# A vision block on one core: three input buffers for the local attention, four staging buffers for value maps, and loads moved in the window attention

## The chip, the core and the metric

The kernel runs on one NeuronCore of a Trainium2 chip, in one launch. Its time is the device time in microseconds; a version's figure is the median over repeated runs on one chip. The engines named here are TensorE (PE, with its weight loads as PEld), VectorE (DVE), ScalarE (ACT), GpSimd (POOL) and SyncE (SP). SP and ACT each also hand DMAs to a queue of their own ("SPq", "ACTq" in the profile), and an engine waits in order: what stands behind a waiting instruction on the same engine waits too.

## The reference

The input is x, 2 images of 256 channels by 56 x 56 pixels. Two residual layers follow, all in float32. Cut to what matters here:

```
x = x + window_attention(groupnorm(x))      # 8 heads of 32; each pixel looks at its 7x7 window,
                                            # softmax(k_centre . (q_window + rel)) times v_window
t = tokens(x)                               # 2 x 3136 tokens of 256
u = layernorm(t)
g = global_attention(u)                     # 8 heads, all tokens of an image
l = local_attention(u)                      # 4 heads of 64, window of 5 tokens, softmax, own q, k, v
t = t + transformer_rest(u, g, l)           # fusion, layer norms, feed-forward
t = t + mixture_of_experts(layernorm(t))    # top 2 of 8 experts
```

## The kernel before, in words

`build` runs the stages one after another; each is a block in which every engine has its own instruction list, and all engines meet at the block's end. Results pass between stages through DRAM scratch. The change touches four stages.

**Maps** (`project_maps`, from L159). For each image, TensorE makes groups in this order: 16 of padded query maps ("n", 8 chunks of 8 rows by 2 halves, L492), 16 of value maps ("v", L499), 14 of centre maps ("c"), then row and column scores ("h", "w"). Groups go round 6 PSUM banks. ScalarE and VectorE copy them out in turn (L236): n chunks to `gnstage`, two buffers, v groups to `gvstage`, two buffers of 124 x 2 x 256, the rest to `gc`, `growsc`, `gcolsc`. SP stores each buffer to `nmap` (L308) or `vmap` (L313) and the rest to `caug` (L320 to L328). A copy waits until the store two buffers back has landed (`wait_staging`, L271). SP's list for image 2 starts with its n stores. VectorE works out the statistics of image 2 between copies of image 1. GpSimd clears two buffers at the start and does nothing else.

**Window attention** (`window_attention`, from L519). 14 strips of 8 rows, each with 4 tiles by 2 head groups, so 112 steps. Per step TensorE makes scores (L650), VectorE the maxima (L752), ScalarE the exponentials (L726), TensorE transposes (L665) and weighs the values (L677), and VectorE normalises and adds into the residual `hxres` (L762 to L769). Strip buffers are double: `hcaug` (L594) and `hnaug`, whose upper rows are the padded query map (L596) and whose lower rows are one-hot positions, constant, loaded once per buffer and head (L720, 16 loads on ACT's queue, ahead of ScalarE's first exponential). VectorE and GpSimd first clear the rows that the loads do not fill. SP's order at the start: identity, strip 0, twelve value windows `hvwin` (L610), strip 1, the residuals of strips 0 and 1 (L602), then a loop.

**Token projections** (`token_projections`, from L791). 14 chunks of 448 tokens, two staging halves; SP stores nine results per chunk (L881), among them `lq`, `lk`, `lv` for the local attention, and waits at the end until all have landed.

**Local attention** (`local_attention`, from L1081). The same 14 chunks, four tiles of 112 queries each, 56 tiles. A chunk needs five loads: two of `lqb` (L1140), `lkb` (L1141), `lvb` (L1144, 116 overlapping key windows), `lmaskb` (L1145). Two input buffers. Per tile: scores (L1169), mask added (L1246), maximum, scaling, exponentials (L1219), transposes (L1178), values weighed (L1188), reciprocal (L1258), product into `lout` (L1262). SP, when the four tiles of chunk c are finished, stores them (L1154) and loads chunk c + 2 into the buffer that came free. The first and last two chunks are written out and the rest runs in a loop (`peeled`), with waits against register values. The first loads, and the constants on VectorE, are the stage's first work:

```
load(0, 0)
load(1, 1)
def body(i):
    for half in range(2):
        c = 2 * i + half
        ge(sp, (normed, (c + 1) * TPC), tick=tick)
        sp.dma_start(chan(sc["lo"])[:, :, bass.ds(c * CHUNK, CHUNK)], o[:, half, :, :]).then_inc(stored[half], 16)
        if unless_last(i, NI):
            load(c + 2, half)
```

## Time and profile before

| | |
|---|---|
| median of three runs | 4924.43 us (4918.21 to 4934.37) |
| profiled execution | 4918.25 us |
| its span, first to last instruction | 4916.5 us |
| PE busy | 4247.8 us (86%) |
| DVE busy | 3103.5 us (63%) |
| ACT busy | 2411.7 us (49%) |
| POOL busy | 486.3 us (10%) |

Times in the profile are microseconds from the span's start. A busy share is a mean over stages with different limits, so a stage is read from its own stretch: the maps run to about 285, the window attention to about 970, the projections to about 1244, the local attention to about 1572; the global attention and the rest follow, untouched. In a timeline row, "[20.58 <-DMA x]" means that the engine stood idle 20.58 us before it, and what released it; "x4" means four instructions in one row. A row of a DMA queue shows the time that the queue took to hand DMAs over, not their transfer. In a window's row come the stretch, its length, the busy time of PE, PEld, DVE, ACT and POOL, the granted clock of TensorE (1.00 is 2.4 GHz, 0.50 is 1.2 GHz), the mean busy share of the 16 DMA engines and GB/s.

### The profile page before, as it was taken

What the parts mean: (1) busy time and instruction counts of PE and PEld (TensorE: products, weight loads), DVE (VectorE), ACT (ScalarE), POOL (GpSimd) and SP (SyncE); (2) the same over time, 40 slices, a digit from 0 to 9 for tenths busy, and PEclk for the clock granted to TensorE, in tenths of its full rate; (3) what the DMA queues carried; (4) which work ended last, traced back from release to release, by engine and by line L of the source; (5) the groups of instructions that cost most, each with busy time, mean ns of one, the idle gap of its engine ahead of it and who ended that gap; (6) DMA issues with size and microseconds to landing.
All of it is one profiled execution on the core that took longest, in us unless ns stands there. A gap on an engine that the chain in (4) does not pass through costs nothing. (4 is left out here: it accounts for less than half of the span.)

```text
span 4916.5 us, 97539 instructions
## 1 busy us (share of the span) xinstructions
PE 4247.8 (86%) x34400; PEld 2493.6 (51%) x34400; DVE 3103.5 (63%) x5255; ACT 2411.7 (49%) x3724; POOL 486.3 (10%) x394
## 2 busy tenths in 40 slices
PE   6949889899454999999999999999998688874995
PEld 3537666656443444444444444455544344443994
DVE  3226656566555777777777777777774387874333
ACT  1114444455222455555555555555555366654662
POOL 0000000000000000000000000000000356632331
PEclk9979999999776899999999999999999899987996
DMA  3453444356334102020110202020001323214436
GB/s 124 119 118 74 94 88 87 89 172 210 104 99 104 37 39 57 30 57 31 49 46 31 57 30 58 30 57 39 30 31 41 104 83 101 89 45 138 126 92 188
DMA packets 290177, 392.84 MB, mean 80 GB/s; under 512 B 84755, under 2 KB 264783, under 8 KB 280946
## 3 DMA queue, kind: packets, MB, share of 16 engines
q1 hardware_dynamic: 265442, 290.29, 22.5%
q10 hardware_dynamic: 12592, 69.02, 3.4%
q0 software_dynamic: 11776, 28.14, 1.7%
q8 instruction: 290, 4.75, 0.4%
q14 instruction: 77, 0.63, 0.0%
HBM read 193.42 MB, written 193.85 MB: 79 GB/s over the span
## 5 line engine op out<-in xcount | busy, mean ns | idle before, releaser
L1524 ACT ACTIVATE kprob<-kscore 128x896 f32<-128x896 f32 x1400 | 1278.2, 917 | 948.4 <-PE kscore L1478 948.4
L1554 DVE TENSOR_REDUCE kpart<-kmps 128x1 f32<-128x448 f32 x2744 | 1580.5, 620 | 255.1 <-PE kmps L1462 248.3
L1488 PE MATMUL kacc<-kprob,kvs 128*64 128x448 f32 x5600 | 1303.9, 543 | 10.0 <-ACT kprob L1524 10.0
L1462 PE MATMUL kmps<-kks,kqs 96*64 96x448 f16 x5488 | 924.2, 359 | 27.1 <-DMA kvs<-scratch_gv 25.8
L1478 PE MATMUL kscore<-kqs,kks 97*64 97x448 f16 x5600 | 773.6, 354 | 14.1 <-DMA kqs<-kmt 7.8
L1462 PEld LDWEIGHTS kmps<-kks,kqs 96*64 96x64 f16 x5488 | 318.8, 109 | 504.6 <-DVE kpart L1554 213.9
L1478 PEld LDWEIGHTS kscore<-kqs,kks 97*64 97x64 f16 x5600 | 325.0, 110 | 455.7 <-issue 321.3
L1488 PEld LDWEIGHTS kacc<-kprob,kvs 128*64 128x64 f32 x5600 | 381.3, 137 | 239.8 <-ACT kprob L1524 103.3
L650 PE MATMUL hscore<-hnaug,hcaug 128*112 128x280 f32 x896 | 256.2, 429 | 96.4 <-DMA hnaug<-in_onehot_dram 46.8
L583 ACT COPY hprobT<-htps 100x448 f32<-100x448 f32 x224 | 109.2, 535 | 325.8 <-PE htps L665 325.7
L650 PEld LDWEIGHTS hscore<-hnaug,hcaug 128*112 128x112 f32 x896 | 155.7, 184 | 162.7 <-issue 100.8
L1572 DVE COPY kaccs<-kacc 128x448 f32<-128x448 f32 x56 | 35.0, 625 | 305.0 <-PE kacc L1488 305.0
L752 DVE TENSOR_REDUCE hnmax<-hscore 112x2 f32<-112x560 f32 x224 | 157.0, 737 | 79.1 <-PE hscore L650 78.8
L665 PE MATMUL htps<-hident,hprob 112*100 112x112 f32 (+1 forms) x1344 | 173.2, 267 | 38.4 <-ACT hprobT L583 35.7
L726 ACT ACTIVATE hprob<-hscore,hnmax 112x280 f32<-112x280 f32 x448 | 186.5, 513 | 19.3 <-DVE hnmax L752 19.3
L1169 PE MATMUL lscore<-lkb,lqb 128*112 128x116 f32 x448 | 75.2, 325 | 131.9 <-DMA lmaskb<-in_lmask_dram 131.9
L665 PEld LDWEIGHTS htps<-hident,hprob 112*100 112x100 f32 (+1 forms) x1344 | 139.3, 129 | 81.7 <-issue 64.6
L1219 ACT ACTIVATE lprob<-lsm,lbias 112x116 f32<-112x116 f32 x224 | 69.3, 379 | 225.0 <-DVE lbias L1253 225.0
L1445 POOL DMA_DIRECT2D scratch_grden<-krden x16 | 8.3, 521 | 1607.0 <-DVE krden L1577 1604.5
L2491 DVE COPY exs<-etps 128x1024 f16<-128x1024 f16 x56 | 38.7, 691 | 201.3 <-PE etps L2386 201.3
L2416 PE MATMUL eops<-ew,ehs 128*128 x1344 | 165.8, 276 | 0.0
L1929 PE MATMUL mps<-matt,mwc 128*128 128x448 f16 x672 | 141.7, 370 | 22.7 <-DMA mtiles<-in_tiles_dram 20.2
(266 smaller groups left out, 5359.6 us busy)
## 6 DMA issues: line engine op xcount, KB each, us to landing
scratch_xrows<-kfill ACTq DMA_DIRECT2D x56, 1040.0 KB, 3.9
ext<-scratch_xrows SPq DMA_DIRECT2D x56, 260.0 KB, 3.1
hcaug<-scratch_caug SPq DMA_DIRECT2D x28, 462.0 KB
cy<-scratch_yrows SPq DMA_DIRECT2D x28, 448.0 KB, 12.5
hnaug<-scratch_nmap SPq DMA_DIRECT2D x28, 434.0 KB
hvwin<-scratch_vmap SPq DMA_DIRECT2D x112, 100.0 KB
kqs<-scratch_gq SPq DMA_DIRECT2D x48, 196.0 KB, 5.9
kks<-scratch_gk SPq DMA_DIRECT2D x24, 392.0 KB, 7.5
```

The lines of the kernel that those rows point to most:

```text
L583: return copy(probT[0:NK[b0], g, heads[0]:heads[-1] + 1, b0:b0 + nb, :], tps[(k + g) % 2][0:NK[b0], 0:4 * TILE].rearrange("p (h b q) -> p ...
L650: last = nc.tensor.matmul(score[0:TILE, h, 0:NKEY], caug[half][g][:, h, x, :], naug[half][g][:, h, :, x * TCOLS:x * TCOLS + WCOLS], start= ...
L665: last = nc.tensor.transpose(bank[0:NK[b], c:c + TILE], prob[:, p, h, K0[b]:K0[b] + NK[b]], ident[0:TILE, 0:TILE])
L726: nc.scalar.activation(prob[:, g, h, :], score[0:TILE, h, 0:NKEY], ACT.Exp, bias=nmax[:, g, h:h + 1]).then_inc(expd, 1)
L752: nc.vector.tensor_reduce(nmax[:, g, 2 * j:2 * j + 2], score[0:TILE, 2 * j:2 * j + 2, 0:NKEY], AX.X, ALU.max, negate=True).then_inc(maxed, 1)
L1462: last = nc.tensor.matmul(mps[h * QT:(h + 1) * QT, m % NMB, 0:CHUNK], qs[target][0:SPLIT, chunk, h, j * QT:(j + 1) * QT], ks[target][0:SPL ...
L1478: ins = nc.tensor.matmul(score[c:c + QT, kt % 2, h, 0:CHUNK], ks[s][:, h, first_key(kt) + c:first_key(kt) + c + QT], qs[s][:, qc, h, :], s ...
L1488: ins = nc.tensor.matmul(acc[at:at + 2 * HD, 0:CHUNK], vs[s][:, kt, h, :, :].rearrange("p a d -> p (a d)"), prob[:, kt % NPB, h, :], start ...
L1524: nc.scalar.activation(prob[:, kt % NPB, :, :], score[:, kt % 2, :, 0:CHUNK], ACT.Exp, scale=float(HD) ** -0.5).then_inc(expd, 1)
L1554: nc.vector.tensor_reduce(part[:, j, kc:kc + 1], mps[:, m % NMB, 0:CHUNK], AX.X, ALU.max).then_inc(reduced, 1)
L1929: last = nc.tensor.matmul(bank, w[:, wp, k, m * P:(m + 1) * P], data[:, xp, k, :], start=k + part == 0, stop=not more and k == tiles - 1 a ...
L2416: last = nc.tensor.matmul(out, hs[:, n % NH, hp, j, s * P:(s + 1) * P], w2[:, wp, bass.ds(e, 1), j * C:(j + 1) * C].rearrange("p e n -> p ...
```

## The change

In the maps, `gvstage` gets four buffers instead of two, and the work buffer `bdwide` now lies in `gc`, so the first centre copies wait for the step that consumes it. The strip buffers `hnaug0` are allocated outside both stages: GpSimd clears them at the start of the maps, and SP, ahead of image 2's first query-map store, loads their eight one-hots and the query map of strip 0. In the window attention ACT's queue loads the first twelve value windows and the eight one-hots of `hnaug1`; SP loads strip 0's score maps, the residual of strip 0, strip 1, the residual of strip 1. In the local attention the inputs have three buffers, allocated ahead of the projections; GpSimd sets the constants during the projections; SP loads the identity and chunks 0 to 2 ahead of the projections' last two chunks' stores, and no longer waits there for the stores to land, which SP does first in the local attention. That stage is written out without a loop. The diff, cut to its core:

```
@@ project_maps @@
+    NVB = 4
-        vstage = sb("gvstage", [VTILE, 2, 2, C])
+        vstage = sb("gvstage", [VTILE, NVB, 2, C])
-        bdwide = sb("gbdwide", [P, NHG, WCOLS, HPG, WIDE])
+        wide_size = NHG * WCOLS * HPG * WIDE
+        bdwide = (cmap[:, :, :, :, :, :].rearrange("p k s t r c -> p (k s t r c)")[:, 0:wide_size]
+                  .rearrange("p (g r h c) -> p g r h c", g=NHG, r=WCOLS, h=HPG))
...
-            if kind == "v" and b * NVG + s >= 2:
-                eng.wait_ge(vstored[s % 2], 16 * ((b * NVG + s) // 2))
+            if kind == "v" and b * NVG + s >= NVB:
+                eng.wait_ge(vstored[s % NVB], 16 * ((b * NVG + s) // NVB))
+            if b == 0 and i in (c_start, c_start + 1):
+                eng.wait_ge(step, 10)
...
+                    if b == 1:
+                        sp.wait_ge(padded, NHG)
+                        for g in range(NHG):
+                            load_onehots(nc, io, sp, naug0, g, ld_h)
+                        for half in nstored:
+                            sp.wait_ge(half, 16 * NCH // 2)
+                        load_window_maps(nc, sc, sp, naug0, 0, ld_s)
                     for s in range(NCH):
...
+def load_window_maps(nc, sc, eng, naugs, u, done):
+    img, strip = divmod(u, STRIPS)
+    for g in range(NHG):
+        eng.dma_start(naugs[g][0:HD, :, :, :].rearrange("p h a b -> p h (a b)"),
+                      sc["nmap"][img, g * P:(g + 1) * P, strip * SROWS * WP:strip * SROWS * WP + WIN].rearrange("(h p) n -> p h n", p=HD)).then_inc(done, 16)
+def load_onehots(nc, io, eng, naugs, g, done):
+    for h in range(HPG):
+        eng.dma_start(naugs[g][HD:AUG, h, :, :].rearrange("p a b -> p (a b)"), io["onehot"]).then_inc(done, 16)
@@ window_attention, SP @@
                 load_strip(0)
-                for m in range(NV):
-                    load_values(m)
+                load_res(0)
                 load_strip(1)
-                for u in range(2):
-                    load_res(u)
+                load_res(1)
@@ window_attention, ScalarE @@
-                for x in range(2):
-                    for g in range(NHG):
-                        a.wait_ge(padded[x][g], 1)
-                        for h in range(HPG):
-                            a.dma_start(naug[x][g][HD:AUG, h, :, :].rearrange("p a b -> p (a b)"), io["onehot"]).then_inc(ld_h[x], 16)
+                for m in range(NV):
+                    load_values(a, m)
+                for g in range(NHG):
+                    a.wait_ge(padded[1][g], 1)
+                    load_onehots(nc, io, a, naug[1], g, ld_h[1])
@@ token projections, SP @@
-                peeled(sp, NI, body)
+                body(0)
+                with sp.Fori(1, NI - 1) as i:
+                    body(i)
+                sp.dma_start(inputs[4][:, :], io["ident"]).then_inc(l_ld_w, 16)
+                sp.wait_ge(zeroed, 64)
                 for half in range(2):
-                    sp.wait_ge(stored[half], 16 * NSTORE * NI)
-                sp.wait_ge(zeroed, 64)
+                    sp.wait_ge(stored[half], 16 * NSTORE * 2)
+                for c in range(LBUF):
+                    load_local(nc, io, sc, sp, inputs, l_ld, c)
+                body(NI - 1)
+            @block.gpsimd
+            def _(g):
+                nc.gpsimd.memset(inputs[5][:, :], 1.0).then_inc(l_consts, 1)
+                for x in range(2):
+                    g.wait_ge(l_consts, x + 1)
+                    nc.gpsimd.memset(inputs[0][(1 - x) * LHD:(2 - x) * LHD, :, x, :, :], 0.0).then_inc(l_consts, 1)
@@ local attention, SP @@
-                peeled(sp, NI, body)
+                for half in range(2):
+                    sp.wait_ge(p_stored[half], 16 * 9 * NI)
+                for c in range(NCHUNK):
+                    sp.wait_ge(normed, (c + 1) * TPC)
+                    sp.dma_start(chan(sc["lo"])[:, :, c * CHUNK:(c + 1) * CHUNK], o[:, c % 2, :, :]).then_inc(stored[c % 2], 16)
+                    if c + LBUF < NCHUNK:
+                        load_local(nc, io, sc, sp, inputs, ld, c + LBUF)
@@ local attention, TensorE; VectorE and ScalarE likewise @@
-                peeled(t, NI, body)
-                weigh(NCHUNK * TPC - 1, 1, TPC - 1)
+                scores(0)
+                for n in range(NT):
+                    if n + 1 < NT:
+                        scores(n + 1)
+                    transposes(n)
+                    if n:
+                        weigh(n - 1)
+                weigh(NT - 1)
```

## Rows read from the trace of the kernel before

**Rows 1.** Waits of the local attention, 1240 to 1575 us: us in total, times, longest
```profile
PE lscore L1169 <- DMA lmaskb<-in_lmask_dram: 131.9, 13, 26.1
```

**Rows 2.** Timeline of the local attention: start, us, engine, line, operation, [idle before <- releaser]
```profile
1259.39 3.40 PE L1169 MATMUL lscore<-lkb,lqb 128*112 128x116 f32 x16 [26.14 <-DMA lmaskb<-in_lmask_dram]
...
1270.72 0.39 DVE L1262 TENSOR_TENSOR lout<-lacc,lrden 128x224 f32<-128x224 f32 x1
...
1287.82 0.39 DVE L1262 TENSOR_TENSOR lout<-lacc,lrden 128x224 f32<-128x224 f32 x1
...
1569.22 0.39 DVE L1262 TENSOR_TENSOR lout<-lacc,lrden 128x224 f32<-128x224 f32 x1
```

**Rows 3.** Timeline of the local attention: the loads of one chunk and who waited
```profile
1282.05 1.27 SPq L1140 DMA_DIRECT2D lqb<-scratch_lq  x2
...
1294.15 1.89 PE L1169 MATMUL lscore<-lkb,lqb 128*112 128x116 f32 x8 [8.26 <-DMA lmaskb<-in_lmask_dram]
```

**Rows 4.** Timeline of the value maps of image 2, ScalarE and VectorE copies into staging
```profile
182.83 0.59 ACT L236 COPY gvstage<-gps 124x512 f32<-124x512 f32 x1 [2.51 <-PE gps L499]
...
189.41 0.59 ACT L236 COPY gvstage<-gps 124x512 f32<-124x512 f32 x1 [6.00 <-DMA scratch_vmap<-gvstage]
...
192.05 0.69 DVE L236 COPY gvstage<-gps 124x512 f32<-124x512 f32 x1 [6.80 <-DMA scratch_vmap<-gvstage]
...
231.91 0.42 DVE L236 COPY gvstage<-gps 124x256 f32<-124x256 f32 x1 [5.56 <-DMA scratch_vmap<-gvstage]
```

**Rows 5.** Window in the value maps of image 2: busy by engine, PEclk, DMA share, GB/s
```profile
184.00:229.00 45.00, 36.42 (x127) 24.48 (x125) 4.84 (x7) 3.52 (x6) 0.00 (x0) 0.89 0.26 75
```

**Rows 6.** Timeline at the start of the window attention, DMA queues, ScalarE and VectorE
```profile
285.35 0.84 SPq L612 DMA_DIRECT2D hident<-in_ident_dram  x1
...
289.91 42.79 ACTq L720 DMA_DIRECT2D hnaug<-in_onehot_dram  x16
...
292.17 44.89 SPq L610 DMA_DIRECT2D hvwin<-scratch_vmap  x12
...
332.73 1.28 ACT L726 ACT_TABLE_LOAD   x1 [74.61 <-issue]
...
344.57 1.67 ACT L726 ACTIVATE hprob<-hscore,hnmax 112x280 f32<-112x280 f32 x4
...
350.61 1.67 SPq L596 DMA_DIRECT2D hnaug<-scratch_nmap  x1
...
368.06 0.28 DVE L769 TENSOR_TENSOR hxres<-hxres,hatt 128x112 f32<-128x112 f32 x1 [20.58 <-DMA hxres<-in_x_dram]
...
369.08 1.65 ACT L726 ACTIVATE hprob<-hscore,hnmax 112x280 f32<-112x280 f32 x4 [19.32 <-DVE hnmax L752]
```

**Rows 7.** Timeline of SP's queue from the projections' last chunks to the local attention
```profile
1207.13 1.08 SPq L881 DMA_DIRECT2D scratch_lv<-ivst  x1
...
1252.93 8.18 SPq L1145 DMA_DIRECT2D lmaskb<-in_lmask_dram  x1
```

**Rows 8.** Windows: the last stores of the projections, the end of the first loads
```profile
1234.00:1244.00 10.00, 0.00 (x0) 0.00 (x0) 0.00 (x0) 0.00 (x0) 0.00 (x0) 0.70 0.87 275
...
1266.00:1268.00 2.00, 2.00 (x14) 1.72 (x15) 1.19 (x2) 0.03 (x1) 0.00 (x0) 0.50 0.14 48
```

**Rows 9.** Timeline: query-map products of image 1, staging copies of image 2
```profile
22.89 27.76 PE L492 MATMUL gps<-gxpad,gwq 128*128 128x496 f32 x64 [4.80 <-DVE gxpad L377]
...
156.98 0.57 ACT L236 COPY gnstage<-gps 128x496 f32<-128x496 f32 x1 [23.70 <-PE gps L492]
...
166.31 0.67 DVE L236 COPY gnstage<-gps 128x496 f32<-128x496 f32 x1 [3.67 <-DMA scratch_nmap<-gnstage]
```

**Rows 10.** Timeline of TensorE in the local attention, one tile at 1.2 GHz
```profile
1264.99 1.76 PE L1169 MATMUL lscore<-lkb,lqb 128*112 128x116 f32 x8
...
1268.59 0.49 PE L1188 MATMUL lacc<-lprobT,lones 116*64 116x112 f32 x4
```

**Rows 11.** Waits of the window attention, 370 to 970 us
```profile
PE hscore L650 <- issue: 26.9, 10, 3.9
```

More of the change, by code:

```diff
@@ L577, in steps, with load_values @@
                 yield i * (2 * STEPS) + j, j // STEPS, j % STEPS // NHG, j % NHG
+        def load_values(eng, m):
+            u, x = divmod(m, TILES)
+            img, strip = divmod(u, STRIPS)
+            for b, (r0, nr) in enumerate(KBLK):
+                rows = sc["vmap"][img, (strip * SROWS + r0) * WP + x * TCOLS:(strip * SROWS + r0) * WP + x * TCOLS + 1, :]
+                src = bass.AP(rows.tensor, rows.offset, [[WP * C, nr], [C, WCOLS], [1, C]])
+                eng.dma_start(vwin[0:nr * WCOLS, m % NV, b, :], src).then_inc(ld_v[m % NV], 16)
         def copy_transposed(eng, copy, n, g, k):
@@ L788, in _, with load_local, project_tokens @@
                 finish(U * STEPS - 1, NI - 1, 1, TILES - 1, 1)
+LBUF = 3
 def token_projections(nc, io, sc):
+    with ExitStack() as ctx:
+        sb = lambda n, s, d=F32: ctx.enter_context(nc.sbuf_tensor(n, s, d))
+        sem = lambda n: ctx.enter_context(nc.semaphore(n))
+        q = sb("lqb", [P, LBUF, 2, CT, CHUNK])
+        k = sb("lkb", [P, LBUF, CT, CHUNK + 2 * HALF])
+        val = sb("lvb", [LKEY, LBUF, TPC, C])
+        mask = sb("lmaskb", [TILE, LBUF, TPC, LKEY])
+        ident = sb("lident", [P, P])
+        ones = sb("lones", [P, LHD])
+        inputs = (q, k, val, mask, ident, ones)
+        ld_w, ld, consts = sem("l_ld_w"), [sem(f"l_ld{i}") for i in range(LBUF)], sem("l_consts")
+        stored, zeroed = [sem(f"i_stored{i}") for i in range(2)], sem("i_zeroed")
+        project_tokens(nc, io, sc, inputs, ld_w, ld, consts, stored, zeroed)
+        attend_locally(nc, io, sc, inputs, ld_w, ld, consts, stored, zeroed)
+def load_local(nc, io, sc, sp, inputs, ld, c):
+    q, k, val, mask = inputs[:4]
+    x = c % LBUF
+    for h in range(2):
+        rows = slice(h * LHD, (h + 1) * LHD)
+        sp.dma_start(q[rows, x, h, :, :], chan(sc["lq"])[rows, :, c * CHUNK:(c + 1) * CHUNK]).then_inc(ld[x], 16)
+    sp.dma_start(k[:, x, :, :], chan(sc["lk"])[:, :, c * CHUNK:(c + 1) * CHUNK + 2 * HALF]).then_inc(ld[x], 16)
+    rows = sc["lv"][c * CHUNK:(c + 1) * CHUNK + 2 * HALF, :]
+    windows = bass.AP(rows.tensor, rows.offset, [[C, LKEY], [TILE * C, TPC], [1, C]])
+    sp.dma_start(val[:, x, :, :], windows).then_inc(ld[x], 16)
+    sp.dma_start(mask[:, x, :, :], io["lmask"][c]).then_inc(ld[x], 16)
+def project_tokens(nc, io, sc, inputs, l_ld_w, l_ld, l_consts, stored, zeroed):
     with ExitStack() as ctx:
@@ L829, in token_projections @@
         ev_a, ev_d = sem("i_ev_act"), sem("i_ev_dve")
-        stored = [sem(f"i_stored{i}") for i in range(2)]
-        zeroed = sem("i_zeroed")
         tick = sem("i_tick")
@@ L1118, in local_attention @@
         order = [(h % 2) * 2 + h // 2 for h in range(LHEADS)]
-        def steps(i):
-            for j in range(STEPS):
-                yield i * STEPS + j, j // TPC, j % TPC
-        def before(n, half, tile, i):
-            if tile:
-                return [(n - 1, half, tile - 1, i)]
-            if half:
-                return [(n - 1, 0, TPC - 1, i)]
-            return [] if isinstance(i, int) and i == 0 else [(n - 1, 1, TPC - 1, i - 1)]
+        NT = NCHUNK * TPC
         with nc.Block() as block:
@@ L1180, in transposes, with weigh @@
                     last.then_inc(t_done, 1)
-                def weigh(n, half, tile):
+                def weigh(n):
+                    c, tile = divmod(n, TPC)
                     ge(t, (t_out, n + 1),
@@ L1186, in weigh @@
                         at = h % 2 * LHD
-                        for part, w in ((0, val[:, half, tile, h * LHD:(h + 1) * LHD]), (1, ones[0:LKEY, :])):
+                        for part, w in ((0, val[:, c % LBUF, tile, h * LHD:(h + 1) * LHD]), (1, ones[0:LKEY, :])):
                             last = nc.tensor.matmul(acc[at:at + LHD, tile % 2, part, h // 2 * TILE:(h // 2 + 1) * TILE], w,
```

163 lines of the change are left out of this document (57 added, 106 removed).

## The prediction, made blind

> **What bounds the kernel now.** I read the per-line waits first, then the timeline of each place that the diff touches, then windows of DMA share. The stages run one after another with a common end, so what is saved in one stage is saved in the whole, unless it returns at a stage's border.
>
> The local attention loses most: TensorE stood 131.9 us before its score products, waiting for the last load of a chunk [rows 1]. With both first chunks loaded, VectorE finishes tiles at an even pace: from 1270.72 to 1287.82 are five tiles, 3.42 us each [rows 2]. All 56 tiles take from 1270.72 to 1569.22, 5.43 us each: between chunks the pace breaks. The reason is the buffer: SP can ask for chunk c+2 only when chunk c is finished, at 1282.05, and its data is usable at 1294.15, 12.1 us later [rows 3]; TensorE has run out of tiles before that.
>
> The value maps wait for their staging buffers. In image 2 the first copy starts at 182.83 and the last at 231.91, 49.1 us for 16 groups, nearly every one released by a store [rows 4], while the DMA engines are busy 0.26 and move 75 GB/s [rows 5].
>
> The window attention starts badly. ScalarE's queue hands over 16 one-hot loads for 42.8 us and is free for its first exponential at 332.73 only; VectorE then waits 20.58 us for the residual, which SP asks for behind twelve value windows and strip 1 [rows 6].
>
> **The change part by part.**
>
> Local attention, three buffers, straight-line code. A chunk's load now has two chunks' compute, 8 x 3.42 = 27.4 us, to land, against 12.1 us [rows 2, 3]. I cost it as hidden; what is late next is VectorE itself. The first finished tile to the last should be 55 x 3.42 = 188.1 us instead of 298.5 [rows 2]: **-110.4 us**. If tiles ran at 5.43 nothing would be won; the nearest row is the five-tile stretch, so I take 3.42. No row shows a better pace, so this end is also the best; the pace of TensorE at its low clock, the other end, is a rival below. The constants (ones, the zero halves of q) go from VectorE to GpSimd in the projections, where GpSimd has nothing to do: nothing.
>
> End of the projections. SP now issues 16 DMAs (identity, three chunks of five) ahead of the last two chunks' 18 stores. It gets there at 1208.2 [rows 7]. Two such loads, the local attention's first work after 1244, kept the DMA engines busy to about 1267 [rows 8], 11 us each, and SP was held on the last DMA until 1261.11 [rows 7], 6 us before the end. Three take 33 us; SP is free at about 1208 + 33 - 6 = 1235. The 18 stores queued behind it want some 19 us: a chunk's nine, less the first, keep the DMA engines 0.87 busy for the ten us from 1234 to 1244 [rows 8]. Compute isn't held, since both staging halves were stored two chunks ago. SP issues the last store at about 1235 + 6 + 19 - 3 = 1257 and the stage ends there, for the wait for landing has moved into the next stage, on SP alone. With data present the first scores start at about 1258 instead of 1259.39 [rows 2]: **-1.4 us**. Ends: SP not held at all, -18; SP held until everything landed, +6. I stay near the middle, as two loads did hold SP.
>
> Value maps, four staging buffers. The first store's buffer is free 6.58 us after its copy began (182.83 to 189.41), the second 2.64 us later [rows 4]: alone a store takes 6 us, behind another 2.64. With two buffers each waits for its own round trip, 3.27 us per group. With four the stores stand in line, and the last copy waits for store 11 instead of 13: 6.58 + 11 x 2.64 = 35.6 instead of 49.1 us, **-13.5 us in each image, -27 in all**. Bounds: 2.64 is the best that two in line show; if the rate stays 3.27, only the two extra buffers count, 6.58 + 11 x 3.27 = 42.6, -6.5 per image. I take 2.64, as it is the direct reading.
> The share of 0.26 [rows 5] looks like a quarter of the DMA engines full all the time, which would speak for 3.27. The Trainium skill, DMA: Bandwidth & Descriptors, "Why a DMA increments its semaphore by 16 and not by 1", says that a transfer issued from SP or ACT uses the largest number of engines up to 16 that divides the slowest dimension of both sides; for these 124 rows that is 4. It gives the first rival; share and rule agree, the 2.64 does not quite.
>
> Position buffers filled during the maps. SP takes eight of the 16 one-hot loads and two window loads ahead of image 2's first query-map store, behind image 1's last score-map stores. The staging that it empties is free at 166.31 [rows 9]. 16 one-hots took 42.79 us [rows 6], 2.67 each, so eight put 21.4 us in front of it; the window loads I give 0.6. TensorE fills six banks meanwhile: it makes a group in 1.73 us (27.76 by 16), the first is copied at 156.98, so it needs the bank of group 5 again at 156.98 + 9 x 1.73 = 172.6 and has had it at 166.9: 5.7 us are covered. 21.4 + 0.6 - 5.7, **+16 us.** Ends: the rate was measured with twelve value windows beside it, so 1.6 each and +8; no cover and slow window loads, +24. The two extra GpSimd clears lie in image 1, where it is idle. The weights now lying in the map buffer cost a wait that VectorE's program order has met already.
>
> Start of the window attention. ACT hands over twelve value windows (moved from SP) and eight one-hots; SP identity, two map loads, the residual, strip 1 and the second residual. 16 one-hots and twelve windows took 47.2 us (289.91 to 337.06); less eight one-hots (21.4) is 25.8. Strip 1 took 15.2 (337.1 to 352.3) [rows 6] and now rides beside; I charge two thirds, 10: ScalarE is free 36 us after the stage starts, against 47.4 (332.73 from 285.35, the stage's first DMA): -11.4. The residual stall goes: between the exponentials of 344.57 and of 369.08 ScalarE stood 19.32 us behind it: -19.3 [rows 6]. **-30.7 us.** Ends: ScalarE as late as before, -19.3; no charge for strip 1, -41. Strip 1 itself is needed only eight steps after strip 0, so its own lateness is covered.
>
> Sum: -110.4 - 1.4 - 27 + 16 - 30.7 = -153.5 us. The profiled execution took 4918.25 us (span 4916.5), which would become 4764.8; it lies 6.2 below the median of 4924.43 of the three runs, and the forecast is for a median: **4771**. About 0.3% (15 us) can be told from no change.
>
> **The rivals.**
>
> Stores at 3.27 us. The stores use a quarter of the DMA engines, and these are full already (share 0.26 [rows 5]); against it stands 2.64 [rows 4]. The gain is 13 instead of 27: 4785.
>
> TensorE becomes the bound of the local attention. In the low-clock tile its work runs from 1264.99 to 1269.08, 4.1 us [rows 10], longer than VectorE's 3.42. The window from 1266 to 1268 shows the 1.2 GHz level (0.50 [rows 8]), and TensorE is not full at 3.42 us. If it stayed there: 56 x (4.1 - 3.42) = +38 us, 4809. Against: five tiles in a row ran at 3.42 [rows 2], although TensorE had been at the low level shortly before [rows 10].
>
> Slower: straight-line code isn't supplied in time. The local attention goes from a loop to 56 tiles written out. TensorE's stalls for "issue" in the window attention were ten of 2.7 us in the mean, the longest 3.9 [rows 11]. One of 2.7 per tile, 56 x 2.7 = 151, is about the point where all is lost; at 3.9 it is 218 us and the kernel takes 4771 + 218 = 4989. Against: the written-out tiles of chunks 0 and 1 already run at 3.42 [rows 2].
>
> The change does not do what it says, if loads with three buffers still land late because a chunk's transfers fill the chunk: 12.1 of 13.7 us leave 1.6 [rows 2, 3]. At 15 us a chunk it is 14 x 1.3 = +18, 4789.
>
> **How the numbers follow.** Forecast as costed 0.57; stores at 3.27, 0.15; TensorE's low clock, wholly or in part, 0.15; transfers filling the chunk 0.09; code supply 0.02; other losses that bring it back to no change 0.02. Low end: the favourable ends of the two starts (about -10 and -17) and of the stall (-9) will not all come, so 4738. High end: TensorE's rival with a worse projection end and stall, 4822. Faster 0.96, same 0.02, slower 0.02.
>
> **What would show it.** Right: the wait of rows 1 nearly gone, finished tiles 3.4 us apart through all 14 chunks; value copies 2.6 us apart once staging is full; a stop of about 16 us on TensorE early in image 2's query maps; first exponential some 36 us after its stage starts, no residual wait; SP's projection stores ending near 1257 less the shift. Wrong: tiles at 4 us, waits for the chunk loads, copies still 3.3 us apart, or ScalarE held by its queue past 47 us.

## The result, and the profile after

The changed kernel takes **4781.15 us** (median of 4 executions, 4774.23 to 4786.0) against 4929.0 (4 executions, 4918.21 to 4934.37) of the kernel before: ratio 0.9702, 95% interval 0.9679 to 0.9724, 147.9 us less. Its profiled execution took 4781.55 us, its span 4779.9 us.

The stages still run one after another, so the first thing to read is where each begins. In the timeline of the changed kernel these are the first load of the window attention, of the projections, the first score product of the local attention and the first load of the global attention:

```profile
289.14 0.76 SPq L641 DMA_DIRECT2D hident<-in_ident_dram  x1
...
943.27 0.89 SPq L918 DMA_DIRECT2D ixin<-scratch_x  x2
...
1229.36 3.41 PE L1211 MATMUL lscore<-lkb,lqb 128*112 128x116 f32 x16 [24.36 <-PEq L914]
...
1425.82 0.84 SPq L1410 DMA_DIRECT2D kqs<-scratch_gq  x2
```

Before, two of these stand in [rows 6] and [rows 2]; the other two, from the timeline of the kernel before:

```profile
970.00 0.89 SPq L861 DMA_DIRECT2D ixin<-scratch_x  x2
...
1572.69 0.85 SPq L1387 DMA_DIRECT2D kqs<-scratch_gq  x2
```

The differences give the account by stage, in us:

| from, to | before | after | moved | predicted |
|---|---|---|---|---|
| start to window attention | 285.35 | 289.14 | +3.8 | -11.0 |
| window attention | 684.65 | 654.13 | -30.5 | -30.7 |
| projections to first local scores | 289.39 | 286.09 | -3.3 | -1.4 |
| local attention | 313.30 | 196.46 | -116.8 | -110.4 |
| global attention to the end (untouched) | 3343.8 | 3354.1 | +10.3 | 0 |

Up to the global attention 146.9 us are gained, close to the difference of the medians, 147.9. The last row is no sign of a cost: from the last local tile to the end, identical work took 3347.3 us in the profile before (the fastest of its four executions), 3357.6 after, and in the experiments below from 3351.2 to 3362.3, with no order in them. One profiled execution says nothing about 10 us there.

Stages that the change touches scatter too, as profiles of the experiments with the same code in a stage show. The window attention of the changed kernel took 648.8 to 665.6 us in six profiles, that of the kernel before 684.65 and 679.5. The maps, up to the next stage's first load, took 287.5 to 294.5 us in five, against 285.35 and 287.0. The local tiles are steady: 180.9 to 182.3 us from the first to the last in seven. So -116.8 is firm, and +3.8 and -30.5 hold to some 10 us only.

**Local attention.** The tile row (durations min/median/max, first and last start) and the window of it, with VectorE as the third pair of figures and the granted clock behind POOL's:

```profile
L1296 DVE TENSOR_TENSOR lout<-lacc,lrden x56: 391/391/393, 1240.8 to 1422.3; 128x224 f32<-128x224 f32 x56
...
1260.00:1380.00 120.00, 91.62 (x1009) 74.65 (x1010) 116.25 (x181) 60.10 (x183) 0.00 (x0) 1.00 0.55 157
```

The tiles run from 1240.8 to 1422.3, 181.5 us or 3.30 us each, against 5.43 [rows 2]. The wait of [rows 1] is gone: VectorE is busy 116.25 of 120 us, TensorE has its 2.4 GHz level, and the loads take 0.55 of the DMA engines' time beside it.

**End of the projections.** SP's queue in the changed kernel (the second number is the time of issuing):

```profile
1189.64 9.74 SPq L850 DMA_DIRECT2D lmaskb<-in_lmask_dram  x1
...
1201.78 8.19 SPq L850 DMA_DIRECT2D lmaskb<-in_lmask_dram  x1
...
1210.02 0.43 SPq L938 DMA_DIRECT2D scratch_xl<-ixl  x1
...
1227.45 1.31 SPq L938 DMA_DIRECT2D scratch_lv<-ivst  x1
```

SP is held on the mask rows of the second and third chunk and gets to the last 18 stores at 1210.02; the first scores start when it has issued the last of them, at 1228.76, TensorE having stood 24.36 us.

**The maps.** ScalarE, VectorE, TensorE and SP's queue in image 2 (chunks 1 and 2 of the query maps are copied from 151.07, chunk 3 waits; value copies from 197.80):

```profile
151.07 0.57 ACT L256 COPY gnstage<-gps 128x496 f32<-128x496 f32 x1 [23.71 <-PE gps L524]
...
154.08 7.93 SPq L172 DMA_DIRECT2D hnaug<-in_onehot_dram  x8
...
165.11 31.95 SPq L337 DMA_DIRECT2D scratch_nmap<-gnstage  x8
183.63 0.57 ACT L256 COPY gnstage<-gps 128x496 f32<-128x496 f32 x1 [28.66 <-DMA scratch_nmap<-gnstage]
...
184.26 11.78 PE L524 MATMUL gps<-gxpad,gwq 128*128 128x496 f32 x24 [18.25 <-ACT gnstage L256]
...
197.80 0.58 ACT L256 COPY gvstage<-gps 124x512 f32<-124x512 f32 x1 [2.51 <-PE gps L531]
...
204.71 0.58 ACT L256 COPY gvstage<-gps 124x512 f32<-124x512 f32 x1 [2.87 <-PE gps L531]
207.76 0.69 DVE L256 COPY gvstage<-gps 124x512 f32<-124x512 f32 x1 [4.09 <-DMA scratch_vmap<-gvstage]
211.46 0.58 ACT L256 COPY gvstage<-gps 124x512 f32<-124x512 f32 x1 [6.17 <-DMA scratch_vmap<-gvstage]
...
235.61 0.42 DVE L256 COPY gvstage<-gps 124x256 f32<-124x256 f32 x1 [4.72 <-DMA scratch_vmap<-gvstage]
```

The windows of the same stretch (the last three figures: granted clock, DMA share, GB/s):

```profile
168.00:173.00 5.00, 0.00 (x0) 0.00 (x0) 0.00 (x0) 0.00 (x0) 0.00 (x0) 0.56 0.92 256
173.00:178.00 5.00, 0.00 (x0) 0.00 (x0) 0.00 (x0) 0.00 (x0) 0.00 (x0) 0.50 0.13 51
...
183.00:198.00 15.00, 13.74 (x34) 7.47 (x35) 3.92 (x6) 3.53 (x7) 0.00 (x0) 0.80 0.48 182
198.00:236.00 38.00, 33.84 (x135) 24.50 (x134) 5.23 (x9) 5.89 (x11) 0.00 (x0) 1.00 0.28 92
```

The same store in the kernel before, with the staging free at 166.31 [rows 9]:

```profile
160.03 22.05 SPq L308 DMA_DIRECT2D scratch_nmap<-gnstage  x8
```

Counted from the first query-map copy (156.98 before, 151.07 after), SP issued its first store after 3.05 us before and after 14.04 now, as it hands over eight one-hots and two window maps first: 11.0 us. The staging then came free 6.3 us after that issue before, and 18.5 us now (165.11 to 183.63): another 12.2 us, in the DMA engines. There the share falls from 0.92 to 0.13 at about 173 us and stays, while every compute engine is idle: most of the data has passed, and what is left goes through few engines. The Trainium skill, DMA: Bandwidth & Descriptors, "Why a DMA increments its semaphore by 16 and not by 1", says that a transfer issued from SP or ACT uses the largest number of engines up to 16 that divides the slowest dimension of both sides; a one-hot has 34 rows, which makes 2 of 16. The 0.13 agrees with it.

**Start of the window attention.** ScalarE's queue and VectorE:

```profile
289.14 28.96 ACTq L615 DMA_DIRECT2D hvwin<-scratch_vmap  x12
...
309.62 0.74 DVE L779 TENSOR_REDUCE hnmax<-hscore 112x2 f32<-112x560 f32 x1 [12.84 <-PE hscore L677]
...
318.14 13.70 ACTq L172 DMA_DIRECT2D hnaug<-in_onehot_dram  x8
331.87 1.28 ACT L753 ACT_TABLE_LOAD   x1 [70.06 <-issue]
...
346.73 0.28 DVE L796 TENSOR_TENSOR hxres<-hxres,hatt 128x112 f32<-128x112 f32 x1
...
348.79 1.66 ACT L753 ACTIVATE hprob<-hscore,hnmax 112x280 f32<-112x280 f32 x4
```

The first maxima are taken at 309.62, but ScalarE is issuing loads until 331.84, 42.7 us after the stage began. The first add to the residual has no wait any more.

### The profile page after: what moved, and what is told of

It reads as the page before. It is cut to its first block and busy times, and to the rows that moved or that the text cites. A ratio compares the mean times of both kernels' runs of the same rounds, so it can differ in the third digit from the quotient of the medians.

```text
span 4779.9 us, 97206 instructions
## 1 busy us (share of the span) xinstructions
PE 4219.4 (88%) x34400; PEld 2481.5 (52%) x34400; DVE 3094.6 (65%) x5251; ACT 2409.5 (50%) x3724; POOL 496.7 (10%) x398
## 3 DMA queue, kind: packets, MB, share of 16 engines
q1 hardware_dynamic: 264554, 290.09, 22.7%
## 5 line engine op out<-in xcount | busy, mean ns | idle before, releaser
L1485 PE MATMUL kmps<-kks,kqs 96*64 96x448 f16 x5488 | 926.9, 358 | 27.8 <-DMA kvs<-scratch_gv 26.5
L753 ACT ACTIVATE hprob<-hscore,hnmax 112x280 f32<-112x280 f32 x448 | 186.2, 513 | 0.0
L2421 PE MATMUL ehps<-exs,ew 128*128 128x256 f16 x1344 | 158.4, 275 | 4.1 <-DVE ew L2525 2.2
L1952 PE MATMUL mps<-matt,mwc 128*128 128x448 f16 x672 | 141.1, 368 | 23.2 <-DMA mtiles<-in_tiles_dram 20.4
L2170 DVE RECIPROCAL mstd<-mstd 128x448 f32<-128x448 f32 x42 | 123.9, 2950 | 57.0 <-ACT mstd L2079 57.0
```

The source lines that it names most:

```text
L753: nc.scalar.activation(prob[:, g, h, :], score[0:TILE, h, 0:NKEY], ACT.Exp, bias=nmax[:, g, h:h + 1]).then_inc(expd, 1)
L1485: last = nc.tensor.matmul(mps[h * QT:(h + 1) * QT, m % NMB, 0:CHUNK], qs[target][0:SPLIT, chunk, h, j * QT:(j + 1) * QT], ks[target][0:SPL ...
L1952: last = nc.tensor.matmul(bank, w[:, wp, k, m * P:(m + 1) * P], data[:, xp, k, :], start=k + part == 0, stop=not more and k == tiles - 1 a ...
L2421: last = nc.tensor.matmul(hps[:, n % 2, j // 2, j % 2 * SLOTS:(j % 2 + 1) * SLOTS], w1[:, wp, bass.ds(e, 1), k * HID + j * P:k * HID + (j ...
```

## The experiments

All runs change the changed kernel unless it is said otherwise; the medians stand against 4781.15. Where an expectation speaks of key maps, it means the maps of `nstage`, the query maps of the text above.

**1. Two input buffers.** What brought the local attention's gain: the third buffer, or the order written out and the early loads?

```diff
-LBUF = 3
+LBUF = 2
```

> The changed kernel with two input buffers for the local attention instead of three; the order written out and the loads ahead of the projections' end stay. Theory (the third buffer is what removes the wait): a chunk is four tiles of 3.30 us, 13.2 us; with two buffers the load of chunk c+2 can be issued only when chunk c is normed, about a tile after chunk c+1 began, so some 10 us are left for a store and five loads that land some 12 us after their issue or later. The wait per chunk comes back at 5 to 10 us, 12 times: the local attention takes 245 to 300 us instead of 181.5 and the kernel 4845 to 4900. Rival (the order written out and the first loads were the gain, the transfers land in time with two buffers too): 181 to 195 us, the kernel 4780 to 4795.

Measured: **4881.73 us** (4880.46 to 4882.85). Waits of the local attention, 1232 to 1530 us (total, times, longest), its tile row and its first scores:

```profile
PE lscore L1211 <- DMA lmaskb<-in_lmask_dram: 106.3, 12, 9.8
...
L1296 DVE TENSOR_TENSOR lout<-lacc,lrden x56: 391/391/393, 1230.6 to 1527.1; 128x224 f32<-128x224 f32 x56
...
1219.51 3.41 PE L1211 MATMUL lscore<-lkb,lqb 128*112 128x116 f32 x16 [13.24 <-PEq L914]
```

The local attention takes 296.5 us, all but the 298.5 of before, and the load wait is back, about 9 us per chunk. Without the third buffer the gain is gone; the written-out code by itself carries next to none. Three buffers with the loop kept were not run. A by-product: with one chunk less to load ahead of the last stores the first scores come at 1219.51, 10 us earlier than with three.

**2. The local part alone.** The kernel before with only the projections' and local attention's part of the change.

```diff
 # maps and window attention as in the kernel before
+LBUF = 3, load_local, project_tokens, attend_locally
```

> The kernel before with the local attention's part of the change alone: three buffers, order written out, three chunks loaded ahead of the projections' last stores; maps and window attention as before. Theory (stages stand one after another, so the parts add up): local attention 117 us shorter as in the changed kernel, the projections' end 1 to 3 us earlier, so 4926 - 119 = 4807 (4801 to 4813), and the rest of the change is worth 26. Rival (the rest of the change is worth nothing or more than 35 us, because the local part gives or takes something at the border): under 4790 or over 4815.

Measured: **4808.9 us** (4797.49 to 4810.15), ratio to the kernel before 0.9749 (0.9735 to 0.9764). Its tile row:

```profile
L1269 DVE TENSOR_TENSOR lout<-lacc,lrden x56: 390/391/392, 1265.3 to 1447.4; 128x224 f32<-128x224 f32 x56
```

182.1 us, as in the changed kernel. 118.6 us less than its kernel before are this part (120.1 in the account by stage); 27.8 us lie between it and the changed kernel (26.7 in the account), so the parts add up.

**3. One-hots behind image 1's value stores.** Do the position loads cost by themselves or by their place?

```diff
                     for s in range(NVG):
                         ... value-map store ...
+                    if b == 0:
+                        ... load_onehots, load_window_maps ...
-                    if b == 1:
-                        ... load_onehots, load_window_maps ...
                     for s in range(NCH):
```

> The changed kernel with the eight one-hot loads and the two window-map loads moved from in front of image 2's key-map stores to behind image 1's value-map stores, ahead of image 1's stores of c, row and column terms; nothing else. Theory (these loads sit on the path only because image 2's first stores stand behind them): the 26.9 and 28.7 us waits of image 2's third key-map copy go, its first value copy comes about 21 us earlier, the maps end at about 263 us instead of 283.8 and the kernel takes about 4760. Rival (they only move their delay: image 1's c, row and column stores stand behind them now, end 10 to 20 us later and hold image 2's stores in their turn): maps end 275 to 290, the kernel 4772 to 4788.

Measured: **4756.49 us** (4750.64 to 4759.74). The last row of the maps, the column scores:

```profile
L267 DVE TENSOR_TENSOR gcolsc<-gps,gcmask x32: 561/562/565, 125.9 to 260.0; 80x392 f32<-80x392 f32 x32
```

The maps' last instruction starts at 260.0 instead of 283.8. The same ten loads show no cost here: image 1's value stores are all issued, and what stands behind them, the stores of the centre maps, is waited for by nobody until image 2's centre maps. Theory held.

**4. Two and eight staging buffers for the value maps.**

```diff
-    NVB = 4
+    NVB = 2   # and, as another run, 8
```

> The changed kernel with two staging buffers for the value maps instead of four, nothing else. Theory (each of the two images gains by the buffers what its copies show): image 2's value copies take 49 us again instead of 37.8 (+11), image 1's map stage ends 5.9 us later, the kernel takes about 4798 (+17). Rival (the gain of the buffers is lost behind them, as in image 1, where 4 of 10 us did not reach the end of the stage, and the stores end when they end): +0 to +8, 4781 to 4789.

Measured: **4808.43 us** (4785.67 to 4818.35), above both; the maps end at 306.5, 22.7 us later:

```profile
L267 DVE TENSOR_TENSOR gcolsc<-gps,gcmask x32: 561/562/566, 137.4 to 306.5; 80x392 f32<-80x392 f32 x32
```

Image 1 accounts for 8.5 of them and image 2's value copies for 14.4. So I had set the buffers' worth too low here. The five executions lie 33 us apart, and the profiled one is the slowest.

> The changed kernel with eight staging buffers for the value maps instead of four, nothing else. Theory (a copy waits only for the store that held its buffer, stores come 2.65 us apart and unhindered copies 1.73 us apart): four fewer stores are waited for, 4 x 2.65 = 10.6 us an image, so image 2's value copies take about 27 us instead of 37.8 and the maps end near 263 us; kernel 4757 to 4765. Rival (the stores end when they end, and what stands behind them in SyncE's queue, the stores of the c maps, waits for them): the copies are shorter but the maps' end moves by under 6 us, 4775 to 4783.

Measured: **4759.72 us** (4753.81 to 4768.06); the maps end at 263.5:

```profile
L267 DVE TENSOR_TENSOR gcolsc<-gps,gcmask x32: 561/562/565, 113.7 to 263.5; 80x392 f32<-80x392 f32 x32
```

The theory held in its sum; image 1 gives 15 and image 2's copies 8.5 us, of which 3.4 go again, mostly behind the copies (50.8 us from the last one to the maps' last instruction, against 48.2). Image 1 gives more than four stores, as TensorE no longer pauses there: its clock is 1.00 from 54 to 93 us, against 0.87 with four buffers.

**5. The residual's order.**

```diff
                 load_strip(0)
-                load_res(0)
                 load_strip(1)
+                load_res(0)
                 load_res(1)
```

> The changed kernel with both residual loads of the window attention behind the loads of strip 2, as in the kernel before; the value windows stay on ScalarE's queue. Theory (with the value windows gone from its queue SyncE has issued everything within 12 us, so the order of the residual is worth nothing): the first adds to the residual find it there, the stage starts within 1 us as before, the kernel takes 4779 to 4784. Rival (the order carries the 19 to 20 us that went from the window attention's start): the add waits for its load 15 to 20 us again, 4796 to 4801.

Measured: **4782.76 us** (4774.5 to 4789.85). SP's queue and the first add:

```profile
296.97 0.94 SPq L639 DMA_DIRECT2D hxres<-in_x_dram  x2
...
342.98 0.28 DVE L796 TENSOR_TENSOR hxres<-hxres,hatt 128x112 f32<-128x112 f32 x1
```

Even behind both strips the residual is asked for at 296.97 and is there. Once the value windows have left SP's queue, "residual loaded first" is worth nothing that shows.

**6. ScalarE's queue free.** The value windows and strip 2's one-hots on SP, behind the first residual.

```diff
                 load_res(0)
+                for m in range(NV):
+                    load_values(sp, m)
                 load_strip(1)
                 load_res(1)
+                ... load_onehots(nc, io, sp, naug[1], g, ld_h[1]) ...
@@ ScalarE @@
-                for m in range(NV):
-                    load_values(a, m)
-                ... load_onehots(nc, io, a, naug[1], g, ld_h[1]) ...
```

> The changed kernel with ScalarE's queue empty at the window attention's start: the twelve value windows go to SyncE's queue behind the first residual load, the eight one-hots for strip 2 behind everything there. Theory (the first exponentials stand behind 42.7 us of DMA issues of ScalarE while their scores are ready at 309.6 and 311.5 us): the exponentials begin at 311 to 314 us after 289 us of maps instead of 333.2, the rest of the first steps follows, about -20 us, the kernel 4757 to 4767. Rival (the DMA engines, at a share of 1.00 from 300 to 310 us, are the limit, and the first value windows now come late): the first weighing or the first add waits for its load, gain under 5 us, 4776 to 4786.

Measured: **4762.21 us** (4756.38 to 4766.26). The stage starts at 294.54 in this profile:

```profile
294.54 1.28 ACT L752 ACT_TABLE_LOAD   x1 [27.32 <-PEq L306]
...
307.11 0.88 ACT L752 ACTIVATE hprob<-hscore,hnmax 112x280 f32<-112x280 f32 x2 [11.29 <-DVE hnmax L778]
...
350.54 4.07 PE L681 MATMUL hscore<-hnaug,hcaug 128*112 128x280 f32 x8 [7.53 <-DMA hnaug<-in_onehot_dram]
```

The exponentials begin 12.6 us after the stage, not 44: 31 us, more than I expected. About a third is given back at strip 2, whose one-hots are now last in SP's queue: TensorE waits 7.53 us for them and then makes eight products in 4.07 us at a granted clock of 0.50, where it takes 2.14 at full clock. The total is that of the theory, by another path. With the residual ahead of the windows on one queue there is no residual wait; in the kernel before it stood behind them and was waited for [rows 6]. That the order matters once the windows are on SP is the likely reading, but no run changes it alone.

This run and experiments 8 to 10, which are built on it, leave out SP's wait until strip 2's buffers have been cleared. Here the clearing ends at 302.2 us and the one-hots are issued from 312.78; a kernel for use needs the wait.

**7. One local chunk ahead of the last stores.** The by-product of experiment 1, used.

```diff
-                for c in range(LBUF):
-                    load_local(nc, io, sc, sp, inputs, l_ld, c)
+                load_local(nc, io, sc, sp, inputs, l_ld, 0)
                 body(NI - 1)
@@ local attention, SP, first @@
+                for c in range(1, LBUF):
+                    load_local(nc, io, sc, sp, inputs, ld, c)
```

> The changed kernel with only local chunk 1 loaded ahead of the projections' last stores; chunks 2 and 3 of the three buffers are loaded as the first work of the local attention's queue. Theory (the loads of chunks 2 and 3, 22.7 us of issues in SyncE's queue, hold the last eighteen stores and so the end of the projections; TensorE was done at 1205 us and waited 24 us): the last store leaves at about 1208 us, the first scores come 18 to 21 us earlier, chunk 2's load lands within 13 us of four tiles or is late by 5 us at most; kernel 4760 to 4770. Rival (the loads only move: chunk 2 and 3 are then late by what was gained): the first tiles of chunks 2 and 3 wait 15 to 20 us together, 4776 to 4785.

Measured: **4764.17 us** (4754.28 to 4773.0). The one chunk that is waited for from 1205 to 1400 us (TensorE's weight load; its product shows the same wait), and the tile row:

```profile
PEld lscore L1212 <- DMA lmaskb<-in_lmask_dram: 4.7, 1, 4.7
...
L1297 DVE TENSOR_TENSOR lout<-lacc,lrden x56: 390/391/392, 1228.5 to 1414.7; 128x224 f32<-128x224 f32 x56
```

From the end of the twelfth chunk's stores to the first scores are 32 us instead of 50, and the tiles take 186.2 instead of 181.5: 13 us by these rows, 17.0 by the medians. The gain stays; the second chunk is late once, by 4.7 us.

**8. The four together.** Experiments 3, 6, 7 and eight staging buffers.

> The changed kernel with four edits together: one-hots and window maps behind image 1's value stores (alone 4756.5), ScalarE's queue empty at the window attention's start, eight staging buffers for the value maps, one local chunk loaded ahead of the projections' end. Theory (the four stand at different places of one chain of stages and add up): -24.6 - 20 - 20 - 14, about 4702. Rival (two of them take the same wait, above all the first and the third, which both hang on SyncE's queue and the DMA engines in the maps): 4720 to 4745.

Measured: **4708.72 us** (4698.9 to 4732.38), ratio to the kernel before 0.9568 (0.954 to 0.9597). That beats both kernels, and against the changed one it keeps 72 of the 82 us that the four brought singly. SP's queue, and the waits from 130 to 205 us:

```profile
93.53 11.79 SPq L172 DMA_DIRECT2D hnaug<-in_onehot_dram  x8
...
134.96 13.84 SPq L357 DMA_DIRECT2D scratch_caug<-gcolsc  x8
148.90 19.38 SPq L330 DMA_DIRECT2D scratch_nmap<-gnstage  x8
...
ACT gnstage L256 <- DMA scratch_nmap<-gnstage: 18.9, 4, 15.7
```

The rival's time was not reached, but the missing ten lie where it put them: the maps' last instruction starts at 249.2, 34.6 us earlier than in the changed kernel, where experiment 3 and eight buffers singly gave 23.8 and 20.3. With eight buffers image 2 begins 13 us earlier than in experiment 3 (VectorE's first query-map copy at 136.84 against 149.74), and now the one-hots do delay something: SP reaches the first query-map store at 148.90, and a copy waits 15.7 us for it, where it waited 5.5 in experiment 3.

**9. Half of the one-hots in each image.** On top of experiment 8.

```diff
+                    sp.wait_ge(padded, NHG)
+                    load_onehots(nc, io, sp, naug0, b, ld_h)
                     if b == 0:
-                        ... both halves of the one-hots ...
```

> The combined kernel (one-hots early, ScalarE's queue free, eight staging buffers, one local chunk early; 4708.7) with the eight one-hot loads cut in two: four stand behind image 1's value stores, four behind image 2's. Theory (such a load costs time only where a store that somebody waits for stands behind it; behind image 2's value stores SyncE waits for the c copies anyway): image 2's third key-map copy waits about 8 us instead of 15.7, the maps end at 242 to 244 us instead of 249.2, kernel 4701 to 4705. Rival (the four in image 2 hold the last stores of the maps and so the window attention's start by what is won): 4706 to 4712.

Measured: **4707.85 us** (4690.43 to 4709.08). Its rows of column scores and tiles:

```profile
L267 DVE TENSOR_TENSOR gcolsc<-gps,gcmask x32: 561/562/566, 112.8 to 241.0; 80x392 f32<-80x392 f32 x32
...
L1295 DVE TENSOR_TENSOR lout<-lacc,lrden x56: 390/391/392, 1155.9 to 1343.9; 128x224 f32<-128x224 f32 x56
```

The maps end at 241.0 instead of 249.2 and the last local tile is 11.6 us earlier than in experiment 8, as the theory says; the medians are equal, and the kernel's time lies in the rival's range. The untouched rest took 3362.3 us in this profile and 3351.2 in that one. The whole time can't tell the two apart; the rows of the maps can.

**10. One-hots ahead of everything.** On top of experiment 8.

```diff
+                sp.wait_ge(padded, NHG)
+                ... load_onehots for both halves ...
                 for b in range(IMGS):
-                    ... load_onehots behind image 1's value stores ...
```

> The combined kernel with the eight one-hot loads ahead of everything that loops over the images: issued from about 17 us, when GpSimd has cleared the buffers and the DMA engines stand idle until 22.7 us. Theory (the gap of 5 us and the low use after it take half of their 21 us; the rest delays image 1's first key-map stores by 5 to 10 us, for which image 2's are 8 to 9 us earlier): 4700 to 4710, no clear difference. Rival (they run beside the image's load on engines of their own and cost nothing): maps end at 240 to 242, kernel 4699 to 4702; other rival (image 1's first stores wait for all of them): 4715 to 4725.

Measured: **4713.6 us** (4707.68 to 4714.59), and the maps end at 254.1:

```profile
L267 DVE TENSOR_TENSOR gcolsc<-gps,gcmask x32: 561/562/565, 126.0 to 254.1; 80x392 f32<-80x392 f32 x32
```

None of the three expectations: image 1 is 13 us later (column scores from 126.0 against 113.0 in experiment 8), more than the 5 to 10 that I gave, and image 2 wins back 8. By the maps' rows the place is 4.9 us worse than behind image 1's value stores; the whole times overlap.

**11. Another order at the window attention's start.** On top of experiment 9, against the wait that experiment 6 left (8.11 us in experiment 9).

```diff
-                ... value windows of all six tiles, strip 2, strip 2's one-hots ...
+                ... value windows of tiles 1 and 2, strip 2's one-hots, strip 2, value windows of tiles 3 to 6 ...
```

> The split kernel (4707.9) with another order in SyncE's queue at the window attention's start: strip 1's maps, its residual, value windows of tiles 1 and 2, then strip 2's eight one-hots, maps and residual, and only then the value windows of tiles 3 to 6. Theory (strip 2's scores wait 8.1 us for their one-hots and restart at 1.2 GHz, since these are last in the queue while value windows of tiles that come 20 us later stand ahead of them): the wait goes, no other comes, 8 to 11 us less, 4697 to 4701. Rival (the value windows of tile 3 now stand behind the one-hots on the same DMA engines and are late in their turn by as much): 4705 to 4712.

Measured: **4717.21 us** (4705.61 to 4720.71); the waits from 255 to 400 us:

```profile
PE hacc L710 <- DMA hvwin<-scratch_vmap: 8.8, 1, 8.8
```

The rival's mechanism held: strip 2 no longer waits, and tile 3 waits 8.8 us for its value window. By the tenth step the stage is 1.7 us behind experiment 9 (64.9 us after its start against 63.2). The rest of the 9 us comes later in the stage, at a granted clock of 0.96 against 0.97, and lies within the scatter of that stage, so it is not shown to come from the order. This order only picked another load to be late.

## Why the prediction came out as it did

It said 4771 (4738 to 4822); measured were 4781.15. Direction, size and most steps held, but one of its terms failed: **the maps**, forecast at -27 + 16 = -11 and measured at +3.8. The local attention was mis-sized the other way by 6.4 us. That the total came within about 10 us is in part luck, as these misses have opposite signs.

- **Local attention, -110.4.** Measured -116.8. The mechanism held and experiment 1 shows it: two buffers bring the wait back. The size was off because 3.42 us per tile is the mean of five gaps, of which four were 3.31 or 3.32 and one 3.84. The second tile in the trace of the kernel before, 3.32 us behind the first [rows 2]:

```profile
1274.04 0.39 DVE L1262 TENSOR_TENSOR lout<-lacc,lrden 128x224 f32<-128x224 f32 x1
```

  In the long gap, from 1277.35 to 1281.19, TensorE had fallen back to a granted clock of 0.50 (from 1276 to 1279). So the sentence that no row shows a better pace was wrong: single gaps showed the 3.30 that the changed kernel keeps. The rivals on TensorE's low clock, on code supply and on loads that fill the chunk fell: clock 1.00, waits of TensorE for "issue" of 0.6 us in all between 1232 and 1425 us, and no load wait.
- **End of the projections, -1.4.** Held: -1.3 from the end of the twelfth chunk's stores (51.2 us before, 49.9 after) and -3.3 for the whole stage. What the text treated as given, three chunks ahead of 18 stores, was the cost: with one chunk, in experiment 7, the first scores come 18 us earlier, which is the favourable end that the prediction gave.
- **Value maps, -27.** Only the rate was right: steady copies are 2.62 to 2.73 us apart, and the rival of 3.27 fell, though the DMA share of 0.28 is still about a quarter. The rule of the Trainium skill that the prediction cites (DMA: Bandwidth & Descriptors, "Why a DMA increments its semaphore by 16 and not by 1") gives 4 engines of 16 for 124 rows, and the share agrees; the step from a quarter of the engines to "full at 3.27" is what was wrong, as 92 GB/s passed through it instead of 75 [rows 5]. In image 2 the copies take 37.8 us instead of 35.6, because the second and third of the stores in line come after 3.05 and 3.70 us: -11.3. In image 1 they take 39.7 instead of 49.5, but the column scores, the image's last rows, start only 5.9 us earlier. This was not foreseen: TensorE's next work in program order is not the centre maps but image 2's statistics, and these wait for VectorE, which makes them between its value copies. The rows of TensorE in image 1, before and after, and of a window behind the latter:

```profile
97.52 0.59 PE L459 MATMUL gps<-gmv,ggavg 128*128 128x4 f32 x2 [14.01 <-DVE gmv L356]
...
90.34 0.59 PE L491 MATMUL gps<-gmv,ggavg 128*128 128x4 f32 x2 [11.41 <-DVE gmv L388]
...
93.00:101.00 8.00, 8.00 (x19) 3.81 (x18) 2.06 (x6) 1.06 (x2) 0.00 (x0) 0.76 0.26 91
```

  TensorE stood 14.01 us there before and still 11.41 now, started the centre maps 7.2 us earlier than before (90.79 against 97.97) and made the first of them at a granted clock of 0.76. Experiment 4 shows the counterpart: with eight buffers there is no pause, and image 1's column scores start 15 us earlier. Read the other way, by taking two buffers out again, experiment 4 puts the term at 22.7 us. Image 1 scatters (its column scores start at 124.7 to 129.8 in five profiles of this code), so the term lies somewhere from 16 to 23 us.
- **Position buffers, +16.** The mechanism held, the size did not: TensorE stood 18.25 us, and the first value copy comes 46.7 us after the first query-map copy instead of 25.85 [rows 4, 9], +20.9. The third chunk's copy is late by 23.2 us, where I had 21.4 + 0.6; the PSUM banks cover 5.0 of it, where I had 5.7; and 2.7 us more come with the restart, at a clock of 0.80 from 183 to 198 us, which the text left out. Experiment 3 shows that the whole term, 23.8 us there, was one of place.
- **Window attention's start, -30.7.** The sum is met, -30.5, by parts that are not, so by luck. ScalarE was free 42.7 us after the stage began, not 36: -4.7 instead of -11.4. The failing step is probably the 21.4 us taken off for eight one-hots, a rate measured with twelve windows beside them: the eight that were left cost 13.70 us. The twelve value windows alone held ScalarE 28.96 us, with the DMA engines at a share of 1.00 from 300 to 310 us. The residual stall went as forecast, -19.4 from the first step's exponentials to the fourth's, but by the windows' leaving SP's queue and not by the order of the residual, as experiment 5 shows. The remaining -6.4 come later in the stage and were in no term. TensorE's clock goes with them: in the 81 us from the fourth step on it was granted 0.94 before, after the stall, and 1.00 now. But 6.4 us are less than the stage scatters, so they are not shown to come from the change.

By sizes then: local attention 6.4 and projections 1.9 better than forecast, maps 14.8 worse, the untouched stages' scatter beside it.

## What to carry to other kernels

Ask of a load that is moved early not only when it is issued but which store or load stands behind it in the DMA engines and who waits for that: eight one-hots and two window maps cost 21 us in front of one store and nothing that shows behind another, and three prefetched chunks cost 13 to 17 us more than one at a border where only one was needed at once. Buffers pay twice where an engine would pause, by the wait itself and by the clock at which TensorE comes back. Read a part's worth from its waits and its pace: the whole time hides a difference of 10 us that such rows show plainly. A stage's length from one profile can mislead by as much; compare it with other profiles of the same code.

## What the runs showed of the hardware that was not expected

- A transfer of few rows leaves most of the DMA engines idle and still holds a full-width store issued after it on the same queue: share 0.13, 18.5 us from the store's issue to the copy it frees (165.11 to 183.63), against 6.3 without them. The Trainium skill, DMA: Bandwidth & Descriptors, "Queues, rings and completion order", says that on each engine descriptors are consumed in ring order. The rows agree, with the share at 0.92 until 173 us and at 0.13 from then on: that would be the store's part on the engines that the one-hots fill. No row here shows single engines.
- After a pause TensorE came back at a lower clock, and it shows in the time: eight score products took 4.07 us at a granted clock of 0.50 after a wait of 7.53 us, and 2.14 us at 1.00 (experiment 6).
- Identical work after the local attention took between 3347.3 and 3362.3 us from one profiled execution to another; TensorE's busy time there, 3047.9 to 3058.0 us, does not follow it. In the window attention the clock goes with the scatter: of six profiles of the same code, the shortest (648.8 us) had a granted clock of 0.98 behind its first 65 us, the two longest (664.2 and 665.6) 0.96.
